# Order of the second norm and the last batches' softmax sums in a one-core transformer block

## Chip, cores and metric

One core of one Trainium2 chip. The metric is the device time of one execution in microseconds (us); lower is better.

## The reference

A transformer layer on x of 8 batches x 128 tokens x 256 features, all in fp32. With a conditioning vector t per batch:

```
ada_rms(x, t, w, tw) = x * rsqrt(mean(x^2) + 1e-6) * (w * (1 + t @ tw.T))
h = ada_rms(x, t, ln1_w, ln1_tw)
q, k, v = h @ Wq.T, h @ Wk.T, h @ Wv.T      # 8 query heads of 32, one k and v head
q, k = rope(q), rope(k)
ctx = softmax(q k^T / sqrt(32)) v           # per batch and head, 128 x 128 scores
x = x + ctx @ Wo.T
h = ada_rms(x, t, ln2_w, ln2_tw)
out = x + (silu(h @ Wg.T) * (h @ Wu.T)) @ Wd.T      # 1024 inner features
```

## The kernel before

Every activation is kept transposed: features on the partitions (two tiles, KT = 2), the 1024 tokens along the free side. The five engines have hand-written queues, and semaphores order them; there is no scheduler. An instruction that waits holds all behind it on its engine.

**Attention** runs over the batches. In step s of TensorE's loop (s = 0 to 7) stand: `scores(s + 1)` (query times key, for the maxima), `scores_t(s)` (transposed scores, to which eight small matmuls, L312, add the negated maxima out of the tile top_t), `values(s - 1)` (L329; four heads at a time: v times probabilities into the left half of a PSUM bank, ones times probabilities into the right half, which gives the softmax sums), a turn of the next rotated queries, a projection, and `turn_top(s + 1)`, a transpose of the cut maxima. ScalarE's step has `exps(s)` in two halves (L497, 128x512 each), copies out of PSUM, `invert_sums(s - 1)` (L502 Ln and L506 Exp of minus it, which gives 1/sum) and `take_top(s + 1)`, the copy of the transposed maxima into top_t (L488). In the profile all ScalarE copies stand at L463, a helper's line. VectorE finds maxima (L681), rotates, and in `norm_ctx(b)` (L687) multiplies the values by the inverse sums. GpSimd cuts the maxima in two fp32r parts (L810, L812).

PSUM has eight banks: r_banks (four, one per group of heads: scores for the maxima in the right halves, transposed scores in the left), x_bank[0] and x_bank[1], y_bank, v_bank. `ctx_bank(b)` says where the values of batch b go: x_bank[1] for odd b, v_bank for even b.

**Second norm, first half** (tokens of batches 0 to 3). At s = 5, behind `values(4)`, TensorE projects their context with Wo (L335) into x_bank[0] and x_bank[1]; VectorE adds the residual (L697); ScalarE squares (L518); GpSimd multiplies by the gain (L826). At s = 6, behind `values(5)`, `sum_squares` (L343) sums the squares over the features into x_bank[0], with a matrix of ones. At s = 7 ScalarE's `root2(0)` takes Ln of it (L525) and Exp of minus half of that (L527), ahead of `exps(7)`. VectorE scales (`scale_h2`, L703), ScalarE rounds the result to fp32r (`cut_h2` into h2_h, L532), and VectorE keeps the rest (`rest_h2` into h2_l, L708).

**MLP.** Each product is made of three fp32r matmuls of 128 x 512 (`three_pass`, L223 to L225): wh times xh, wh times xl, wl times xh, where xh is the rounded part and xl the rest. `gate_up(h, i)` makes gate and up of 128 inner features for a half h of the tokens, `silu` (L539) and `activate` (L717 to L721) form their product and cut it, `down(h, i)` adds it to the x_banks. TensorE's order: `values(6)`, `values(7)`, `gate_up(0, 0)`, `gate_up(0, 1)`, Wo for the late half of the tokens (L335 into y_bank and v_bank), then the rest. ScalarE rounds the weights of chunks 6 to 12 between the first activations; GpSimd forms their rests (L817), then the late half's summed squares, gains and the squares' rest (L832, L826, L836), which TensorE sums at L351 and L352.

What is waited for around the change: `exps(b)` waits for `values(b - 2)`, whose operand it overwrites; `invert_sums(b)` for `values(b)` and, before its Exp, for `norm_ctx(b - 2)`; `values(b)` for `norm_ctx(b - 2)`, which read the same bank; the first gate for h2_h and h2_l of each feature tile; the late Wo for `norm_ctx(7)`.

ScalarE's function tables: one set is loaded by name ahead of attention (L559), which has Exp and Ln; the loads in the MLP (for Silu, Ln and Exp) are not in the code but were added when it was compiled.

Of the kernel before, what the change touches and what calls it, by code (L numbers as in the profile page):

```python
# [11 lines left out]
ACT = mybir.ActivationFunctionType  # L12
# [3 lines left out]
B, S, D = 8, 128, 256  # L16
# [6 lines left out]
KT = D // P  # L23
# [8 lines left out]
SCALE = float(np.float32(1.0) / np.sqrt(np.float32(HD)))  # L32

RG = 4
QT = KT * S
# [34 lines left out]
def block_program(nc, smalls, pos, x_t, tw1, tw2, wqkv, weights, consts, out_t):  # L70
    with ExitStack() as ctx:
# [98 lines left out]
        def half(h):  # L170
            return slice(h * HT, (h + 1) * HT)
# [9 lines left out]
            return x_bank[b % 2 if b < 4 else 0]  # L181

        def ctx_bank(b):
            return x_bank[1] if b % 2 else v_bank

        half_heads = [slice(0, RG // 2), slice(RG // 2, RG)]
# [34 lines left out]
        def _(pe):  # L221
            def three_pass(dst, wh, wl, xh, xl, first=True, last=True):
                pe.matmul(dst, wh, xh, start=first, stop=False)  # L223
                pe.matmul(dst, wh, xl, start=False, stop=False)  # L224
                return pe.matmul(dst, wl, xh, start=False, stop=last)  # L225

            def warm_up(n):
                for _ in range(n):
# [71 lines left out]
            def scores_t(b):  # L300
                if b + 1 == B:
                    pe.wait_ge(top_ready, B)
                    pe.wait_ge(exp_done, B - 1)
                for j in range(RG):
                    pe.matmul(r_banks[:, j, 0:QT], qk_t[row(j), b % 3, 2 * S:3 * S], qk_t[row(j), b % 3, 0:QT],  # L305
                              start=True, stop=False, tile_position=(HD * j, 0))
                pe.wait_ge(toptr_ready, b + 1)
                if b == 0:
                    pe.wait_ge(pick_ready, 1)
                for g in range(KT):  # L310
                    for j in range(RG):
                        mm = pe.matmul(r_banks[:, j, g * S:(g + 1) * S], pick[row(j), g:g + 1].to_broadcast([HD, P]),  # L312
                                       top_t[row(j), b % 2, :], start=False, stop=g == KT - 1, tile_position=(HD * j, 0))
                mm.then_inc(s2_done, 1)

            def values(b):
                pe.wait_ge(exp_done, b + 1)
                if b == 0:
                    pe.wait_ge(ln1_ready, len(ss1_batches))
                elif b == 1:  # L320
                    pe.wait_ge(turned_ready, 2 * 4)
                    pe.wait_ge(v_ready, 4)
                else:
                    pe.wait_ge(ctx_ready, b - 1)
                if b == B - 3:
                    pe.wait_ge(x2_ready, KT)
                for n, w in enumerate((v[:, b, :], ones[:, 0:HD])):
                    for j in range(RG):
                        mm = pe.matmul(ctx_bank(b)[HD * j:HD * (j + 1), n * QT:(n + 1) * QT], w, prob[:, b % 2, j, :],  # L329
                                       start=True, stop=True, tile_position=(0, HD * j))  # L330
                mm.then_inc(vl_done, 1)
# [7 lines left out]
            def sum_squares():  # L339
                pe.wait_ge(x2_ready, 1)  # L340
                for k in range(KT):
                    pe.wait_ge(sq2_ready, k + 1)
                    mm = pe.matmul(x_bank[0][:, :], ones[:, :], square2[:, k, :], start=k == 0, stop=k == KT - 1)  # L343
                mm.then_inc(ss2_done, 1)
# [9 lines left out]
            def gate_up(h, i):  # L354
                n = h * IT + i
                chunk = gate_chunk(i)
                pe.wait_ge(wl_ready, chunk + 1)
                if n == 0:
                    pe.wait_ge(exp_done, B)
                if n >= 2:  # L360
                    pe.wait_ge(g_free, n - 1)
                cols = [slice(k * 2 * P + i % 2 * P, k * 2 * P + i % 2 * P + P) for k in range(KT)]
                for k in range(KT):
                    if i == 0:
                        pe.wait_ge(h2h_ready, KT * h + k + 1)
                        pe.wait_ge(h2l_ready, KT * h + k + 1)
                    mm = three_pass(r_banks[:, n % 2, :], w_h[:, chunk, cols[k]], w_l[:, chunk, cols[k]],
                                    h2_h[:, k, half(h)], h2_l[:, k, half(h)], first=k == 0, last=k == KT - 1)
                mm.then_inc(g_full, 1)
                if n >= 2:  # L370
                    pe.wait_ge(u_free, n - 1)
                for k in range(KT):
                    mm = three_pass(r_banks[:, 2 + n % 2, :], w_h[:, chunk + 1, cols[k]], w_l[:, chunk + 1, cols[k]],
                                    h2_h[:, k, half(h)], h2_l[:, k, half(h)], first=k == 0, last=k == KT - 1)
                mm.then_inc(u_full, 1)
# [39 lines left out]
            for s in range(B):  # L415
                if s + 1 < B:
                    scores(s + 1)
                scores_t(s)
                if s >= 1:
                    values(s - 1)  # L420
                if s == 0:
                    project(3)
                if s + 2 < B:
                    turn_qk(s + 2)
                if s == 0:
                    pe.wait_ge(gain2_ready, KT)
                    first_squares(3)
                if 1 <= s and s + 3 < B:
                    project(s + 3)
                if s == B - 3:  # L430
                    pe.wait_ge(ld_w[0], 16)
                    pe.wait_ge(turned_ready, 2 * B)
                    pe.wait_ge(v_ready, B)
                    pe.wait_ge(ctx_ready, HB)
                    out_project(x_bank[0], 0, 0, wo_done)
                    out_project(x_bank[1], 0, 1, wo_done)
                if s == B - 2:
                    sum_squares()
                if s + 1 < B:
                    turn_top(s + 1)  # L440
            values(B - 1)
# [17 lines left out]
        def _(act_e):  # L459
# [30 lines left out]
            def exps(b):  # L490
                act_e.wait_ge(s2_done, b + 1)
                if b >= 2:
                    act_e.wait_ge(vl_done, b - 1)
                for i, js in enumerate(half_heads):
                    if i == 1 and b + 1 < B:
                        act_e.wait_ge(topb_ready, b + 1)
                    nc.scalar.activation(prob[:, b % 2, js, :], r_banks[:, js, 0:QT], ACT.Exp,  # L497
                                         scale=SCALE).then_inc((expa_done, exp_done)[i], 1)

            def invert_sums(b):  # L500
                act_e.wait_ge(vl_done, b + 1)
                nc.scalar.activation(sum_ln[:, b % 2, :], ctx_bank(b)[:, QT:2 * QT], ACT.Ln).then_inc(ln_ready, 1)  # L502
                act_e.wait_ge(ln_ready, b + 1)
                if b >= 2:
                    act_e.wait_ge(ctx_ready, b - 1)
                nc.scalar.activation(sum_inv[:, b % 2, :], sum_ln[:, b % 2, :], ACT.Exp, scale=-1.0).then_inc(inv_ready, 1)  # L506
# [61 lines left out]
            for s in range(B):  # L568
                if s == B - 2:
                    square_x2(0, 1)  # L570
                if s == B - 1:
                    root2(0)
                exps(s)
                if s + 2 < B:
                    take_qk(s + 2)
                if s == 0:
                    root1(3)
                if s >= 1:
                    invert_sums(s - 1)
                if s == B - 3:  # L580
                    square_x2(0, 0)
                if s + 1 < B:
                    take_top(s + 1)
                cut_weights(CUTS_BY_STEP[s])
            cut_h2(0)
            invert_sums(B - 1)
            for h in range(2):
                for i in range(IT):
                    silu(h, i)
# [14 lines left out]
        def _(dve):  # L604
# [157 lines left out]
            for s in range(B):  # L762
                if s == B - 3:
                    norm_ctx(s - 2)
                if s == B - 2:
                    residual1(0, 1)
                    norm_ctx(s - 2)
                if s + 1 < B:
                    maxima(s + 1)
                if 2 <= s < B - 3:  # L770
                    norm_ctx(s - 2)
                if s == 1:
                    scale_turn(3)
                if s + 3 < B:
                    rotate(s + 3)
                if s == B - 3:
                    residual1(0, 0)
                if s == B - 1:
                    norm_ctx(s - 2)
            scale_h2(0)  # L780
            rest_h2(0)
            norm_ctx(B - 2)
            norm_ctx(B - 1)
            for h in range(2):
                for i in range(IT):
                    activate(h, i)
# [134 lines left out]
```

## Time and profile before

| | us |
|---|---|
| median of 3 runs | 127.42 |
| the runs | 126.92, 127.42, 128.57 |
| profiled execution | 126.87 |
| its span in the profile | 124.9 |
| busy: TensorE matmul, weight load | 117.4, 87.9 |
| busy: VectorE, ScalarE, GpSimd | 75.6, 57.9, 32.5 |

The span is from the first to the last instruction; the 1.97 us around it belong to the execution too. Busy times are the time in which an engine's instructions run; TensorE's matmuls overlap and their ends are modelled, so a busy TensorE is not one at its peak. All starts below are us from the span's start.

### The profile page before, as it was taken

What the parts mean: (1) busy time and instruction counts of PE and PEld (TensorE: products, weight loads), DVE (VectorE), ACT (ScalarE), POOL (GpSimd) and SP (SyncE); (2) the same over time, 40 slices, a digit from 0 to 9 for tenths busy, and PEclk for the clock granted to TensorE, in tenths of its full rate; (3) what the DMA queues carried; (4) which work ended last, traced back from release to release, by engine and by line L of the source; (5) the groups of instructions that cost most, each with busy time, mean ns of one, the idle gap of its engine ahead of it and who ended that gap; (6) DMA issues with size and microseconds to landing.
All of it is one profiled execution on the core that took longest, in us unless ns stands there. A gap on an engine that the chain in (4) does not pass through costs nothing.

```text
span 124.9 us, 2166 instructions
## 1 busy us (share of the span) xinstructions
PE 117.4 (94%) x808; PEld 87.9 (70%) x808; DVE 75.6 (61%) x155; ACT 57.9 (46%) x113; POOL 32.5 (26%) x45
## 2 busy tenths in 40 slices
PE   6989799999999995899999999999999999999990
PEld 6957487666764651784788788788887887878860
DVE  2879795877974625489492928564456453255342
ACT  4395576887766669970443677510111101110100
POOL 1026346325441610099599300000000000000000
PEclk9999999999999999999999999999999999999999
DMA  2899990000000000000000000000400000000004
GB/s 59 241 318 387 391 336 5 0 5 0 3 5 0 0 5 0 0 0 0 0 5 0 0 0 0 0 0 0 168 0 5 0 0 0 0 0 3 0 0 168
DMA packets 5209, 6.57 MB, mean 53 GB/s; under 512 B 720, under 2 KB 3152, under 8 KB 5200
## 3 DMA queue, kind: packets, MB, share of 16 engines
q1 hardware_dynamic: 5056, 6.44, 15.1%
q8 instruction: 6, 0.10, 0.3%
q10 hardware_dynamic: 144, 0.00, 0.1%
q14 instruction: 3, 0.02, 0.1%
HBM read 5.40 MB, written 1.05 MB: 52 GB/s over the span
## 4 chain that ended last, share of the span: by engine, by line
PE 86%; DMA 4%; ACT 3%; DVE 2%; SPq 1%; issue 1%; POOL 0%; DVEq 0%; POOLq 0%
PE r_banks L223 12%; PE r_banks L225 12%; PE r_banks L224 12%; PE x_bank L262 7%; PE x_bank L223 6%; PE x_bank L225 6%; PE x_bank L224 6%; PE r_banks L290 4%; DMA wqkv_s<-in_wqkv 4%; PE x_bank L335 3%; PE y_bank L273 2%; PE r_banks L305 2%; PE v_bank L329 2%; PE x_bank L329 2%; PE x_bank L343 2%; PE v_bank L335 1%
## 5 line engine op out<-in xcount | busy, mean ns | idle before, releaser
L539 ACT ACTIVATE gate<-r_banks 128x512 f32<-128x512 f32 x16 | 9.5, 598 | 38.5 <-PE r_banks L225 38.4
L223 PE MATMUL r_banks<-h_h,w_h 128*128 128x512 f32 x64 | 25.9, 405 | 1.0 <-DVE h_l L708 1.0
L717 DVE TENSOR_TENSOR act<-r_banks,gate 128x512 f32<-128x512 f32 x16 | 11.0, 690 | 23.8 <-PE r_banks L225 20.1
L225 PE MATMUL r_banks<-h_h,w_l 128*128 128x512 f32 x64 | 25.3, 395 | 0.0
L224 PE MATMUL r_banks<-h_l,w_h 128*128 128x512 f32 x64 | 25.1, 393 | 0.0
L817 POOL TENSOR_TENSOR w_l<-w_s,w_h 128x512 fp32r<-128x512 f32 x12 | 16.7, 1407 | 17.0 <-ACT w_h L463 17.0
L223 PEld LDWEIGHTS r_banks<-h_h,w_h 128*128 128x128 f32 x64 | 12.0, 188 | 4.4 <-issue 1.4
L721 DVE TENSOR_TENSOR act_l<-act,act_h 128x512 fp32r<-128x512 f32 x16 | 14.0, 874 | 0.5
L224 PEld LDWEIGHTS r_banks<-h_l,w_h 128*128 128x128 f32 x64 | 12.0, 188 | 3.1 <-issue 0.2
L225 PEld LDWEIGHTS r_banks<-h_h,w_l 128*128 128x128 f32 x64 | 12.0, 188 | 3.1
L223 PE MATMUL x_bank<-act_h,w_h 128*128 128x512 f32 x32 | 12.7, 398 | 0.0
L225 PE MATMUL x_bank<-act_h,w_l 128*128 128x512 f32 x32 | 12.6, 395 | 0.0
L224 PE MATMUL x_bank<-act_l,w_h 128*128 128x512 f32 x32 | 12.6, 392 | 0.0
L681 DVE TENSOR_REDUCE top<-r_banks 128x4 f32<-128x512 f32 (+1 forms) x15 | 10.2, 720 | 2.8 <-issue 1.8
L497 ACT ACTIVATE prob<-r_banks 128x512 f32<-128x512 f32 x16 | 9.4, 596 | 4.9 <-PE r_banks L312 2.5
L262 PE MATMUL x_bank<-wqkv_s,norm 128*128 128x320 f32 x32 | 10.2, 442 | 0.6 <-DMA wqkv_s<-in_wqkv 0.6
L719 DVE CAST act_h<-act 128x512 fp32r<-128x512 f32 x16 | 8.8, 548 | 0.5
L225 PEld LDWEIGHTS x_bank<-act_h,w_l 128*128 128x128 f32 x32 | 6.0, 188 | 1.5
L463 ACT ACTIVATE w_h<-w_s 128x512 fp32r<-128x512 f32 x12 | 7.1, 622 | 0.0
L224 PEld LDWEIGHTS x_bank<-act_l,w_h 128*128 128x128 f32 x32 | 6.0, 188 | 1.5
L262 PEld LDWEIGHTS x_bank<-wqkv_s,norm 128*128 128x128 f32 x32 | 5.4, 190 | 2.2 <-DMA wqkv_s<-in_wqkv 0.8
L223 PEld LDWEIGHTS x_bank<-act_h,w_h 128*128 128x128 f32 x32 | 6.0, 188 | 1.4
(104 smaller groups left out, 167.6 us busy)
## 6 DMA issues: line engine op xcount, KB each, us to landing
w_s<-in_weights SPq DMA_DIRECT2D x13, 256.0 KB, 6.4
x<-in_x_t SPq DMA_DIRECT2D x3, 256.0 KB, 5.4
out_t<-x SPq DMA_DIRECT2D x3, 256.0 KB, 2.0
tw_s<-in_tw SPq DMA_DIRECT2D x2, 256.0 KB, 4.1
wqkv_s<-in_wqkv SPq DMA_DIRECT2D x1, 320.0 KB, 4.8
x<-in_x_t SPq DMA_DIRECT2D x2, 128.0 KB, 2.8
out_t<-x SPq DMA_DIRECT2D x2, 128.0 KB, 1.9
ident<-in_consts SPq DMA_DIRECT2D x1, 64.0 KB, 5.0
```

What stands on the lines that cost most here:

```text
L223: pe.matmul(dst, wh, xh, start=first, stop=False)
L224: pe.matmul(dst, wh, xl, start=False, stop=False)
L225: return pe.matmul(dst, wl, xh, start=False, stop=last)
L262: mm = pe.matmul(qkv_bank(b)[:, 0:QKV], norm[:, k, toks(b)], wqkv_s[:, k, :], start=k == 0, stop=k == KT - 1)
L463: return nc.scalar.activation(dst, src, ACT.Copy)
L497: nc.scalar.activation(prob[:, b % 2, js, :], r_banks[:, js, 0:QT], ACT.Exp, scale=SCALE).then_inc((expa_done, exp_done)[i], 1)
L539: nc.scalar.activation(gate[:, n % 2, :], r_banks[:, n % 2, :], ACT.Silu).then_inc(g_free, 1)
L681: ve.tensor_reduce(top[:, b % 2, js, :], r_banks[:, js, QT:2 * QT].rearrange("p j (g t) -> p j g t", g=KT), AX.X, ALU.max, negate=True).th ...
L717: ve.tensor_tensor(act[:, n % 2, :], r_banks[:, 2 + n % 2, :], gate[:, n % 2, :], ALU.mult).then_inc(u_free, 1)
L719: ve.tensor_copy(act_h[:, n % 3, :], act[:, n % 2, :]).then_inc(acth_ready, 1)
L721: ve.tensor_tensor(act_l[:, n % 3, :], act[:, n % 2, :], act_h[:, n % 3, :].bitcast(F32), ALU.subtract).then_inc(actl_ready, 1)
L817: gp.tensor_tensor(w_l[:, n, :], w_s[:, n, :], w_h[:, n, :].bitcast(F32), ALU.subtract).then_inc(wl_ready, 1)
```

## The change

On TensorE, `sum_squares` moves ahead of `values(5)`. On ScalarE, `root2(0)` moves ahead of `take_top(7)`, the copy of the last maxima (it stood behind it, ahead of `exps(7)`), and the inverse sums of batches 5 and 6 move behind `cut_h2(0)`, to that of batch 7. On VectorE, the context product of batch 5 moves behind `rest_h2(0)`, where those of batches 6 and 7 stand. `values(7)` writes into x_bank[0], the bank of the sum of squares, and waits for the root's Ln, not for the context product of batch 5. The exponentials of batch 7 become one instruction over all four r_banks. The first gate of each half of the tokens issues wh times xh and wl times xh of a feature tile, which need only h2_h, and then waits for h2_l.

```diff
--- before.py
+++ after.py
@@ -181,6 +181,8 @@
             return x_bank[b % 2 if b < 4 else 0]
 
         def ctx_bank(b):
+            if b == B - 1:
+                return x_bank[0]
             return x_bank[1] if b % 2 else v_bank
 
         half_heads = [slice(0, RG // 2), slice(RG // 2, RG)]
@@ -224,6 +226,13 @@
                 pe.matmul(dst, wh, xl, start=False, stop=False)
                 return pe.matmul(dst, wl, xh, start=False, stop=last)
 
+            def first_gate(h, k, dst, wh, wl):
+                pe.wait_ge(h2h_ready, KT * h + k + 1)
+                pe.matmul(dst, wh, h2_h[:, k, half(h)], start=k == 0, stop=False)
+                pe.matmul(dst, wl, h2_h[:, k, half(h)], start=False, stop=False)
+                pe.wait_ge(h2l_ready, KT * h + k + 1)
+                return pe.matmul(dst, wh, h2_l[:, k, half(h)], start=False, stop=k == KT - 1)
+
             def warm_up(n):
                 for _ in range(n):
                     pe.matmul(r_banks[:, 3, 0:P], ones[:, :], ones[:, :], start=True, stop=True)
@@ -320,8 +329,10 @@
                 elif b == 1:
                     pe.wait_ge(turned_ready, 2 * 4)
                     pe.wait_ge(v_ready, 4)
+                elif b < B - 1:
+                    pe.wait_ge(ctx_ready, b - 1)
                 else:
-                    pe.wait_ge(ctx_ready, b - 1)
+                    pe.wait_ge(ln2_ready, 1)
                 if b == B - 3:
                     pe.wait_ge(x2_ready, KT)
                 for n, w in enumerate((v[:, b, :], ones[:, 0:HD])):
@@ -362,10 +373,10 @@
                 cols = [slice(k * 2 * P + i % 2 * P, k * 2 * P + i % 2 * P + P) for k in range(KT)]
                 for k in range(KT):
                     if i == 0:
-                        pe.wait_ge(h2h_ready, KT * h + k + 1)
-                        pe.wait_ge(h2l_ready, KT * h + k + 1)
-                    mm = three_pass(r_banks[:, n % 2, :], w_h[:, chunk, cols[k]], w_l[:, chunk, cols[k]],
-                                    h2_h[:, k, half(h)], h2_l[:, k, half(h)], first=k == 0, last=k == KT - 1)
+                        mm = first_gate(h, k, r_banks[:, n % 2, :], w_h[:, chunk, cols[k]], w_l[:, chunk, cols[k]])
+                    else:
+                        mm = three_pass(r_banks[:, n % 2, :], w_h[:, chunk, cols[k]], w_l[:, chunk, cols[k]],
+                                        h2_h[:, k, half(h)], h2_l[:, k, half(h)], first=k == 0, last=k == KT - 1)
                 mm.then_inc(g_full, 1)
                 if n >= 2:
                     pe.wait_ge(u_free, n - 1)
@@ -416,6 +427,8 @@
                 if s + 1 < B:
                     scores(s + 1)
                 scores_t(s)
+                if s == B - 2:
+                    sum_squares()
                 if s >= 1:
                     values(s - 1)
                 if s == 0:
@@ -434,8 +447,6 @@
                     pe.wait_ge(ctx_ready, HB)
                     out_project(x_bank[0], 0, 0, wo_done)
                     out_project(x_bank[1], 0, 1, wo_done)
-                if s == B - 2:
-                    sum_squares()
                 if s + 1 < B:
                     turn_top(s + 1)
             values(B - 1)
@@ -491,6 +502,9 @@
                 act_e.wait_ge(s2_done, b + 1)
                 if b >= 2:
                     act_e.wait_ge(vl_done, b - 1)
+                if b == B - 1:
+                    nc.scalar.activation(prob[:, b % 2, :, :], r_banks[:, :, 0:QT], ACT.Exp, scale=SCALE).then_inc(exp_done, 1)
+                    return
                 for i, js in enumerate(half_heads):
                     if i == 1 and b + 1 < B:
                         act_e.wait_ge(topb_ready, b + 1)
@@ -568,14 +582,14 @@
             for s in range(B):
                 if s == B - 2:
                     square_x2(0, 1)
-                if s == B - 1:
+                exps(s)
+                if s == B - 2:
                     root2(0)
-                exps(s)
                 if s + 2 < B:
                     take_qk(s + 2)
                 if s == 0:
                     root1(3)
-                if s >= 1:
+                if 1 <= s < B - 2:
                     invert_sums(s - 1)
                 if s == B - 3:
                     square_x2(0, 0)
@@ -583,7 +597,8 @@
                     take_top(s + 1)
                 cut_weights(CUTS_BY_STEP[s])
             cut_h2(0)
-            invert_sums(B - 1)
+            for b in range(B - 3, B):
+                invert_sums(b)
             for h in range(2):
                 for i in range(IT):
                     silu(h, i)
@@ -775,12 +790,10 @@
                     rotate(s + 3)
                 if s == B - 3:
                     residual1(0, 0)
-                if s == B - 1:
-                    norm_ctx(s - 2)
             scale_h2(0)
             rest_h2(0)
-            norm_ctx(B - 2)
-            norm_ctx(B - 1)
+            for b in range(B - 3, B):
+                norm_ctx(b)
             for h in range(2):
                 for i in range(IT):
                     activate(h, i)
```

## Rows read from the trace of the kernel before

**Rows 1.** The page: TensorE's busy tenths and granted clock in the span's 40 slices.

```profile
PE   6989799999999995899999999999999999999990
...
PEclk9999999999999999999999999999999999999999
```

**Rows 2.** All waits of TensorE: us in total, times, longest.

```profile
PE r_banks L223 <- DVE h_l L708: 1.0, 1, 1.0
...
PE x_bank L329 <- ACT prob L497: 0.8, 1, 0.8
```

**Rows 3.** Chain of waits, 41 to 51.5 us: start, us, what.

```profile
42.62 1.00 PE x_bank L329 x16
43.62 1.91 PE x_bank L343 x4
...
49.45 0.70 DVE h_l L708
...
50.29 0.47 PE r_banks L223
```

**Rows 4.** Timeline of ScalarE, 36 to 64 us: start, length, instruction, [idle before].

```profile
42.02 0.63 ACT L518 ACTIVATE square<-x 128x512 f32<-128x512 f32 x1 [0.34 <-DVE x L697]
...
43.45 0.60 ACT L497 ACTIVATE prob<-r_banks 128x512 f32<-128x512 f32 x1 [0.18 <-DVE top L681]
...
45.69 0.28 ACT L463 ACTIVATE top_t<-y_bank 128x128 fp32r<-128x128 f32 x1 [0.92 <-PE y_bank L297]
45.86 0.68 ACT L525 ACTIVATE rstd<-x_bank,eps 128x512 f32<-128x512 f32 x1
46.57 0.63 ACT L527 ACTIVATE rstd<-rstd 128x512 f32<-128x512 f32 x1
47.11 1.07 ACT L497 ACTIVATE prob<-r_banks 128x512 f32<-128x512 f32 x2
48.06 0.39 ACT L502 ACTIVATE sum_ln<-v_bank 128x256 f32<-128x256 f32 x1
...
48.81 1.13 ACT L463 ACTIVATE h_h<-h 128x512 fp32r<-128x512 f32 x2
...
50.68 1.28 ACT L539 ACT_TABLE_LOAD   x1
```

**Rows 5.** Timeline of TensorE, 36 to 64 us.

```profile
46.02 0.45 PE L312 MATMUL r_banks<-top_t,pick 32*128 32x128 f32 x8
...
48.23 0.64 PE L329 MATMUL x_bank<-prob,v 128*32 128x256 f32 x8 [0.77 <-ACT prob L497]
...
55.98 1.88 PE L335 MATMUL y_bank<-ctx_n,w_s 128*128 128x512 f32 x4
```

**Rows 6.** Timeline of VectorE, 36 to 64 us.

```profile
47.24 1.29 DVE L703 TENSOR_TENSOR h<-h,rstd 128x512 f32<-128x512 f32 x2 [2.01 <-ACT rstd L527]
...
50.66 0.42 DVE L687 TENSOR_TENSOR ctx_n<-v_bank,sum_inv 128x256 f32<-128x256 f32 x1
...
53.38 0.69 DVE L717 TENSOR_TENSOR act<-r_banks,gate 128x512 f32<-128x512 f32 x1 [1.97 <-PE r_banks L225]
...
59.47 0.68 DVE L697 TENSOR_TENSOR x<-y_bank,x 128x512 f32<-128x512 f32 x1
```

**Rows 7.** Timeline of GpSimd, 36 to 64 us.

```profile
42.06 1.04 POOL L826 TENSOR_TENSOR h<-x,gain 128x512 f32<-128x512 f32 x1 [0.61 <-DVE x L697]
...
53.17 7.54 POOL L817 TENSOR_TENSOR w_l<-w_s,w_h 128x512 fp32r<-128x512 f32 x5 [8.62 <-ACT w_h L463]
```

**Rows 8.** Timeline of all engines, 68 to 76 us.

```profile
68.61 1.29 POOL L836 TENSOR_TENSOR square_l<-square,square_h 128x512 fp32r<-128x512 f32 x1
...
70.04 1.28 ACT L525 ACT_TABLE_LOAD   x1
...
72.02 0.39 PE L351 MATMUL y_bank<-square_h,ones_r 128*128 128x512 f32 x1
...
73.39 1.28 ACT L527 ACT_TABLE_LOAD   x1
```

## Prediction

> **What bounds the kernel now.** I read the page first. TensorE is busy in nearly every slice and its granted clock is full, 2.4 GHz, in all forty slices [rows 1], so time can come only from instructions taken off TensorE or from holes in its queue. The change removes no matmul; it must live from holes. The view of TensorE's waits lists all of them: two in the stretch of the change, 0.8 us for the exponentials of the last batch and 1.0 us for the rounding rest of the second norm [rows 2]. The chain of waits shows what lies ahead of the second [rows 3]: values of batch 5 (1.00 us), sum of squares (1.91), copy of the maxima, the root's logarithm, exponentials of batch 7, inverse sums of batch 6, rounding of h2, the rest on VectorE, gate. The chain goes through ScalarE there, and ScalarE's own timeline [rows 4] gives the durations. From 50.29 us on TensorE doesn't wait, so what the first gate matmul gains, the end gains, if nothing later falls due too soon.
>
> Upper bound: the two holes are 0.77 us (so the timeline [rows 5]) and 1.0 us [rows 2], 1.77 us together. More can't be had.
>
> **The chain worked out, in times of the profiled execution.**
>
> Step 1, the sum ahead of the values. The matmuls ahead (batch 6's scores) end at 42.62, where the values start in the chain [rows 3]. The sum takes 1.91 us and now starts there: done at 44.53 in place of 45.53. It needs the second square, done at 42.65 [rows 4]; only the second half of its matmuls reads it, some 0.9 us in, so it doesn't wait. The values of batch 5 follow and take the same 1.00 us; the same work stands ahead of the transpose of the maxima, which stays near 45.4 and ends at 45.66. Batch 5's values finish 1.9 us later; their readers are moved behind the rounding, and the exponentials of batch 7, which reuse their operand, start only at 46.6. Cost nothing.
>
> Step 2, the root ahead of the maxima copy. ScalarE ends batch 6's exponentials at 44.05 [rows 4]; the moved inverse sums leave it free. The logarithm runs from 44.57 to 45.25, the root's Exp from 45.28 (0.71 us behind, as in the rows) to 45.91. Before it was done at 47.20, so VectorE's scaling moves from 47.24 [rows 6] to 45.95 and the first half of h2 is ready at 46.64. GpSimd's product with the gain, its other input, is done at 43.10 [rows 7].
>
> Step 3, what is queued behind the root: the copy of the maxima. It was issued at 45.69. Now it comes after the root's Exp, at the distance of the rows (46.57 to 47.11, 0.54 us): 45.82. Loss 0.13. The second half of batch 7's scores starts at 46.15 in place of 46.02 and ends 0.45 us later, 46.60 [rows 5].
>
> Step 4, exponentials of batch 7. They waited for the root on ScalarE (47.11), though the scores had ended at 46.47. Now they start at 46.64. They become one instruction of 128x1024, a shape that this trace lacks. From 0.39 us at 256 columns and 0.60 at 512 [rows 4] comes 0.21 us per 256, so 1.02; the bounds are 0.60 (the 512 row itself) and 1.20 (twice it). I take 1.03, near the pair's 1.07: end 47.67 in place of 48.18, 0.51 us earlier. The fusion is worth only some 0.04; the rest is the root's removal.
>
> Step 5, values of batch 7. They start 0.05 us behind the exponentials [rows 4, 5]: 47.72 in place of 48.23; batch 6's values, 1.00 us from 46.5, are through by 47.6. The bank of the sum has been read by the logarithm by 45.25, so the new wait costs nothing; the old one, for batch 5's context product, would now cost much, because that product is moved back. TensorE is free 1.00 us later, at 48.72.
>
> Step 6, rounding and its rest. The rounding started at 48.81, behind batch 6's inverse (48.06 to 48.81, 0.75 us) [rows 4]. Now it follows the exponentials with the usual overlap of 0.12: 47.55, done 48.17, 1.26 us earlier. The rest on VectorE is done 0.72 us behind, 48.89, as 49.43 to 50.15 before; the second half's rounding at 48.7 and its rest at 49.5.
>
> Step 7, gate. Before, the first matmul needed the rest: 49.45 and 0.70, that is 50.15, and 0.14 us to start, 50.29 [rows 3]. Now the two that read only the rounded part go first. That part is there at 48.17, so the start is TensorE's own queue, 48.72. The matmuls follow each other at some 0.235 us (50.29 to 55.98 is 24 of them [rows 3, 5]); the third, which reads the rest, is due at 49.2 (there 48.89), the fourth needs the second rounded half at 49.4 (there 48.7), the sixth the second rest at 49.9 (there 49.5). No stall. Without the new order it would start at 49.03; this part is worth 0.3.
>
> Sum: 50.29 less 48.72 is 1.57; I keep 1.5 for start-up gaps.
>
> **What becomes late.** Three inverse sums now stand between rounding and gate activation: from 48.57, each 0.75 us apart, the last done at 50.9. The table load follows (before from 50.68, 1.28 us [rows 4]) and ends at 52.2, 0.24 us later than before, though its gate is ready 1.5 us sooner. VectorE's context products end near 51.35 (0.42 us each [rows 6]). The late output projection was at 55.98 [rows 5] and will ask at 54.5: 3.1 us of slack. The third gate, near 57.9, needs the first activation (0.60 us behind the load, 52.8): 5 us. VectorE's first product at 53.38 [rows 6] becomes 52.83, and its late residual, 59.47, some 0.5 earlier; GpSimd's row of weight rests, 53.17 and 7.54 us [rows 7], slides by at most 0.24, where its third result is due at 66. The last of GpSimd's results, the rest of the late squares, was done at 69.90 and read at 72.02 [rows 8]. Even if it slid by 0.24 it would stand at 70.14 against 70.5. I cost all of this at nothing.
>
> **A rule and a row.** ScalarE's first root has no table load around it [rows 4]; the second has 1.28 us ahead of the logarithm and 1.28 again ahead of the Exp [rows 8]. The code loads by name a set ahead of the first and not ahead of the second. The Trainium skill, page "ScalarE: Activation LUTs", section "Table sets: the hidden batching unit", says that ln and then exp need one load, since one set holds both. At the second root this case's trace disagrees: two loads. By the rule the moved root is free of loads, by the second root's rows it could bring two; the named set is still loaded at its new place, so I side with none. The other outcome is the third rival.
>
> **Rivals.**
>
> Less than the full gain (126.1). The fused exponentials cost over 1.2 us, or the copy of the maxima is held longer; every tenth there goes through values 7 to the gate. For it: ScalarE reads across four banks, which no row shows; against: length alone sets the durations of the rows. At 1.8 us for the instruction the gain is 1.5 - 0.8 = 0.7.
>
> The lead is given back later (126.6). ScalarE, VectorE and GpSimd gain 0.5 us or lose 0.24 while TensorE gains 1.5; if one of them falls due, TensorE waits and up to 1.3 us return. Against it: the tightest place has 0.36 us to spare even by the pessimistic count, and between 50.29 and 122 TensorE doesn't wait now.
>
> Slower, by the place of the root (127.4). The copy of the maxima stands behind the root on ScalarE. Up to a sum ready at 44.4 nothing happens; each microsecond after that delays copy, scores, exponentials, values and gate one for one. My sum is ready at 44.53; from about 46.0 the kernel is slower than before. Two table loads would do this: one from 44.05 to 45.33, logarithm to 46.0, one to 47.3, Exp to 47.95, the copy at 47.85 in place of 45.82. That is 2.0 us against 1.5 gained: 126.87 + 0.5. For it: the second root. Against it: no load at the first.
>
> The change doesn't do what it says (126.9): the first gate still waits for the rest, because something else on ScalarE holds the rounding. Against: its queue is in order and each entry is counted above.
>
> **Numbers.** The profiled execution took 126.87 us for a span of 124.9; 1.5 less is 125.37. The median of the runs shown, 127.42, is 0.55 above it, but the fastest, 126.92, agrees with it; I put the forecast at 125.5. Chances: forecast (125.0 to 125.9) 0.72; less than the full gain 0.12; given back 0.07; slower by the root's place 0.04; no effect 0.03; a median lower than any of these 0.02. The lower end: 1.77 off 126.87 is 125.1, and 0.3 for the spread of a median: 124.8. The upper end takes in the partial gains, the runs' own scatter above the profiled one, and touches the slower rival: 127.2. Two per cent is about what a measurement of this kernel can tell from no change: 2.5 us off the median, 124.9, is beyond the holes' 1.77, so faster by over 2% gets 0.07, for scatter and a chip where both shift; slower by over 2% (129.97) 0.02; within, 0.91.
>
> **What the profile after should show.** Sum of squares starting near 42.6, logarithm near 44.6, no table load before the activation; maxima copy near 45.8; one 128x1024 exponential of 1.0 us near 46.6; values of batch 7 near 47.7; rounding near 47.6; first gate matmul near 48.8 with no wait for the rest; TensorE's two waits of 0.8 and 1.0 gone or below 0.2; three inverse sums ending near 50.9; late output projection near 54.5 with no wait for a context product; no new wait of TensorE behind it. The forecast is wrong if the gate starts after 49.3, or if it starts at 48.8 and the span shrinks by under 1 us.

## The result and the profile after

The changed kernel took 125.28 us (median of 4 runs, 125.16 to 125.94) against 127.17 us of the kernel before (median of 4, 126.91 to 128.57) on the same chip: ratio 0.9854, 95% interval 0.9827 to 0.9881. It is faster beyond its interval, and by less than 2%. The medians' 1.9 us is more than the 1.77 us that the two holes of the kernel before could give; the interval, 1.5 to 2.2 us, takes in less than that, and the profiles below say 1.5. The profiled execution took 125.36 us with a span of 123.4, against 126.87 and 124.9.

The waits of TensorE over the whole span, after:

```profile
PE r_banks L238 <- POOL ones L811: 1.0, 1, 1.0
PE y_bank L306 <- POOL top_cut L825: 0.9, 1, 0.9
PE x_bank L271 <- DVE norm L646: 0.9, 1, 0.9
```

This is the whole list: three waits, the last of them over at 15.2 us. The two of [rows 2] are gone. The granted clock is as in [rows 1]:

```profile
PEclk9999999999999999999999999999999999999999
```

The chain of waits after, for the same stretch as [rows 3]:

```profile
42.73 1.91 PE x_bank L354 x4
44.64 1.00 PE x_bank L340 x16
45.64 0.26 PE y_bank L306
45.90 0.65 PE r_banks L314 x8
46.55 0.20 PE r_banks L321 x8
...
46.76 1.03 ACT prob L506
...
47.84 1.07 PE x_bank L340 x16
48.91 0.44 PE r_banks L231
```

Before, this part of the chain ran through nine instructions of ScalarE and VectorE between the sum and the gate. Now it crosses to ScalarE once, for the exponentials (46.76), and the root, the rounding and its rest hang beside it. ScalarE's timeline, beside [rows 4]:

```profile
44.68 0.69 ACT L539 ACTIVATE rstd<-x_bank,eps 128x512 f32<-128x512 f32 x1 [0.53 <-PE x_bank L354]
45.40 0.63 ACT L541 ACTIVATE rstd<-rstd 128x512 f32<-128x512 f32 x1
45.94 0.28 ACT L474 ACTIVATE top_t<-y_bank 128x128 fp32r<-128x128 f32 x1
46.76 1.02 ACT L506 ACTIVATE prob<-r_banks 128x1024 f32<-128x1024 f32 x1 [0.55 <-PE r_banks L321]
47.68 1.14 ACT L474 ACTIVATE h_h<-h 128x512 fp32r<-128x512 f32 x2
...
50.57 0.42 ACT L520 ACTIVATE sum_inv<-sum_ln 128x256 f32<-128x256 f32 x1
51.01 1.28 ACT L553 ACT_TABLE_LOAD   x1
52.30 0.60 ACT L553 ACTIVATE gate<-r_banks 128x512 f32<-128x512 f32 x1
```

The root's logarithm starts 1.18 us sooner, with no table load; the rounding (h_h) 1.13 us sooner. TensorE, beside [rows 5]:

```profile
46.27 0.45 PE L321 MATMUL r_banks<-top_t,pick 32*128 32x128 f32 x8
...
47.84 0.64 PE L340 MATMUL x_bank<-prob,v 128*32 128x256 f32 x8
...
48.84 0.51 PE L231 MATMUL r_banks<-h_h,w_h 128*128 128x512 f32 x1
49.18 0.40 PE L232 MATMUL r_banks<-h_h,w_l 128*128 128x512 f32 x1
49.42 0.40 PE L234 MATMUL r_banks<-h_l,w_h 128*128 128x512 f32 x1
...
54.55 1.88 PE L346 MATMUL y_bank<-ctx_n,w_s 128*128 128x512 f32 x4
```

The gate starts at 48.84 in place of 50.29; its two matmuls on the rounded part (L231, L232) go ahead of the one on the rest (L234), and none waits. The late projection is at 54.55 in place of 55.98, also without a wait. VectorE, beside [rows 6]:

```profile
46.06 1.29 DVE L718 TENSOR_TENSOR h<-h,rstd 128x512 f32<-128x512 f32 x2 [1.95 <-ACT rstd L541]
48.34 1.29 DVE L723 TENSOR_TENSOR h_l<-h,h_h 128x512 fp32r<-128x512 f32 x2 [0.98 <-ACT h_h L474]
...
51.02 0.42 DVE L702 TENSOR_TENSOR ctx_n<-x_bank,sum_inv 128x256 f32<-128x256 f32 x1 [0.30 <-ACT sum_inv L520]
53.00 0.69 DVE L732 TENSOR_TENSOR act<-r_banks,gate 128x512 f32<-128x512 f32 x1 [1.56 <-ACT gate L553]
```

The last context product ends at 51.44, 3.1 us before it is read. The late half's squares, beside [rows 8], in the timeline of all engines:

```profile
67.39 1.29 POOL L849 TENSOR_TENSOR square_l<-square,square_h 128x512 fp32r<-128x512 f32 x1
...
70.58 0.40 PE L362 MATMUL y_bank<-square_h,ones_r 128*128 128x512 f32 x1
```

Done at 68.68, read at 70.58: 1.9 us of room. GpSimd is 1.22 us sooner here, though its row of weight rests started 0.33 us later; before, it stood 1.51 us for ScalarE in the midst of that row. The row before, then after, in GpSimd's timeline:

```profile
62.21 2.73 POOL L817 TENSOR_TENSOR w_l<-w_s,w_h 128x512 fp32r<-128x512 f32 x2 [1.51 <-ACT w_h L463]
```

```profile
53.50 10.23 POOL L830 TENSOR_TENSOR w_l<-w_s,w_h 128x512 fp32r<-128x512 f32 x7 [8.84 <-ACT w_h L474]
```

**How runs are compared below.** The start of attention depends on when loads land: batch 7's first scores (the row L290 before, L299 in the changed kernel) start at 41.15 to 42.25 us in the fourteen profiles of this study, and this moves the end of the span with it. So beside the ratio I give the tail, the span less that start: 124.9 - 41.29 = 83.6 before, 123.4 - 41.40 = 82.0 after. The same for the start of the last matmul, which the rows give to a hundredth, is 121.25 - 41.29 = 79.96 before and 119.82 - 41.40 = 78.42 after: the change takes 1.54 us off. Each such figure is of one profile. Two of the kernels below, three copies more and the named set, came within 0.01 us of 78.42, while their ratios and the changed kernel's, 0.9854, 0.9869 and 0.9885, differ by 0.003; so effects of a few tenths of a microsecond are read from the rows and not from the ratios. The ratios leave out executions more than 1.5% above the fastest of the same kernel; of the ten with the old bank four are left.

### The profile page after: what moved, and what is told of

It reads as the page before. It is cut to its first block, busy times and chain, and to the rows that moved or that the text cites. A ratio compares the mean times of both kernels' runs of the same rounds, so it can differ in the third digit from the quotient of the medians.

```text
span 123.4 us, 2161 instructions
## 1 busy us (share of the span) xinstructions
PE 117.2 (95%) x808; PEld 87.5 (71%) x808; DVE 77.0 (62%) x155; ACT 57.8 (47%) x112; POOL 32.5 (26%) x45
## 4 chain that ended last, share of the span: by engine, by line
PE 88%; DVE 5%; DMA 2%; issue 1%; ACT 1%; POOL 0%; DVEq 0%; POOLq 0%
PE r_banks L226 11%; PE r_banks L225 11%; PE r_banks L227 11%; PE x_bank L271 7%; PE x_bank L226 6%; PE x_bank L225 6%; PE x_bank L227 6%; PE r_banks L299 4%; PE x_bank L340 3%; PE r_banks L314 3%; PE x_bank L346 3%; PE y_bank L282 2%; PE v_bank L340 2%; DMA pos_i<-in_pos 2%; PE x_bank L354 2%; DVE angle L634 1%
## 5 line engine op out<-in xcount | busy, mean ns | idle before, releaser
L225 PE MATMUL r_banks<-h_h,w_h 128*128 128x512 f32 x60 | 24.1, 401 | 0.0
L226 PE MATMUL r_banks<-h_l,w_h 128*128 128x512 f32 x60 | 23.8, 397 | 0.0
L227 PE MATMUL r_banks<-h_h,w_l 128*128 128x512 f32 x60 | 23.6, 393 | 0.0
L225 PEld LDWEIGHTS r_banks<-h_h,w_h 128*128 128x128 f32 x60 | 11.3, 188 | 3.1 <-issue 0.2
L226 PEld LDWEIGHTS r_banks<-h_l,w_h 128*128 128x128 f32 x60 | 11.3, 188 | 2.8 <-issue 0.2
L227 PEld LDWEIGHTS r_banks<-h_h,w_l 128*128 128x128 f32 x60 | 11.3, 188 | 2.7
L511 ACT ACTIVATE prob<-r_banks 128x512 f32<-128x512 f32 x14 | 8.4, 597 | 4.9 <-PE r_banks L321 2.5
L734 DVE CAST act_h<-act 128x512 fp32r<-128x512 f32 x16 | 9.7, 606 | 0.5
```

Source lines behind the costliest of these rows:

```text
L734: ve.tensor_copy(act_h[:, n % 3, :], act[:, n % 2, :]).then_inc(acth_ready, 1)
```

## The experiments

All but the first change the changed kernel. "Tail" is as defined above; 82.0 is the changed kernel's. The last column is the start of the last matmul, counted from batch 7's first scores, less the changed kernel's 78.42.

| what is different | ratio to before [95%] | tail, us | last matmul, us |
|---|---|---|---|
| gate order alone, on the kernel before | 0.9972 [0.9944, 1.0000] | 83.0 | +1.00 (before: +1.54) |
| gate order back | 0.9903 [0.9869, 0.9937] | 82.4 | +0.30 |
| sum back | 0.9971 [0.9946, 0.9996] | 83.0 | +0.97 |
| sum and root back | 0.9925 [0.9892, 0.9958] | 82.4 | +0.42 |
| root back | 0.9926 [0.9892, 0.9960] | 82.6 | +0.58 |
| inverse sums ahead of the rounding | 0.9972 [0.9945, 0.9999] | 83.3 | +1.21 |
| values of batch 7 in the old bank | 1.0085 [1.0028, 1.0143] | 85.9 | +3.84 |
| two exponentials | 0.9907 [0.9878, 0.9935] | 82.1 | +0.06 |
| two table loads at the root | 1.0078 [1.0031, 1.0125] | 85.4 | +3.33 |
| three copies more on ScalarE | 0.9869 [0.9840, 0.9897] | 82.0 | +0.01 |
| eight copies more on ScalarE | 1.0080 [1.0051, 1.0109] | 84.5 | +2.48 |
| named table set at the second root | 0.9885 [0.9855, 0.9915] | 82.0 | 0.00 |

**The gate's order, alone and taken back.** In the kernel before:

```diff
 for k in range(KT):
     if i == 0:
-        pe.wait_ge(h2h_ready, KT * h + k + 1)
-        pe.wait_ge(h2l_ready, KT * h + k + 1)
-    mm = three_pass(...)
+        mm = first_gate(...)      # wh*xh, wl*xh, wait for the rest, wh*xl
+    else:
+        mm = three_pass(...)
```

> The kernel before with only the new order of the first gate (two matmuls on the rounded part, then the wait for the rest). My theory: before, the gate waited only for the rest, 0.7 us behind the rounding; two matmuls of 0.235 us now fit in that wait, so the end comes 0.45 to 0.5 us earlier: ratio to before 0.996. Rival (the rest was all that held the gate): the whole wait of 1.0 us goes, ratio 0.992.

In the changed kernel, the same lines the other way round:

> The changed kernel with the first gate's order of before. My theory: the gate starts with the rest, at 49.2 in place of 48.84, a loss of 0.3 us: ratio to before 0.988 against 0.985 of the change. Rival (the gate order makes the gain, the rest of the change only supplies it): a loss of 1 us or more, ratio 0.993 or above.

TensorE's timeline of the first and TensorE's waits of the second:

```profile
50.25 0.47 PE L229 MATMUL r_banks<-h_h,w_h 128*128 128x512 f32 x1 [0.26 <-ACT h_h L470]
50.56 0.40 PE L230 MATMUL r_banks<-h_h,w_l 128*128 128x512 f32 x1
50.88 0.50 PE L232 MATMUL r_banks<-h_l,w_h 128*128 128x512 f32 x1
```

```profile
PE r_banks L225 <- DVE h_l L716: 0.3, 1, 0.3
```

Alone, the order turns the wait of 1.0 us into one of 0.26 for the rounding, and the third matmul comes just behind the rest: the last matmul comes 0.54 us sooner (0.45 to 0.5 expected). Taken back, a wait of 0.3 for the rest returns and costs 0.30 us (0.3 expected). The ratios are wide, and the first one's interval just reaches 1; the rows decide.

**Sum and root, three ways.** The sum behind the values again:

```diff
 scores_t(s)
-if s == B - 2:
-    sum_squares()
 if s >= 1:
     values(s - 1)
+if s == B - 2:
+    sum_squares()
```

> The changed kernel with the sum of squares behind the values of batch 5 again, the root still ahead of the maxima copy. My theory (root's place: each microsecond of a later sum delays copy, scores, exponentials and values one for one): sum ready 1.0 us later, first gate at 49.8, loss 0.9 to 1.0 us, ratio to before 0.993. Rival (the copy isn't on the path; only the inverse sums' move and the gate order matter): loss below 0.2, ratio 0.986.

TensorE's timeline, then ScalarE's:

```profile
47.02 0.44 PE L321 MATMUL r_banks<-top_t,pick 32*128 32x128 f32 x8 [0.85 <-ACT top_t L474]
```

```profile
45.45 0.69 ACT L539 ACTIVATE rstd<-x_bank,eps 128x512 f32<-128x512 f32 x1 [1.53 <-PE x_bank L354]
...
46.70 0.26 ACT L474 ACTIVATE top_t<-y_bank 128x128 fp32r<-128x128 f32 x1
```

The logarithm waits for the sum until 45.45, the copy goes at 46.70 behind the root, and TensorE stands 0.85 us for it. From the start of batch 7's scores the sum is ready 1.0 us later, and the last matmul comes 0.97 us later: one for one.

Then the root back as well, and the root back alone:

```diff
-exps(s)
-if s == B - 2:
+if s == B - 1:
     root2(0)
+exps(s)
```

> The changed kernel with both the sum and the root at their places of before; the bank, the one exponential, the moved inverse sums and the gate order stay. My theory: the copy goes at 45.8, the root holds the exponentials of batch 7 until 47.2, values 48.3, gate 49.35: loss 0.5 us, less than with the sum moved back alone; ratio to before 0.989. Rival (sum and root are the gain): loss 1.5 us, ratio 0.997 or more.

> The changed kernel with the root behind the maxima copy, ahead of the exponentials of batch 7, the sum still early. My theory: from the start of batch 7's scores the gate comes as in the run with sum and root both back (7.87 us, against 7.44 in the change), since the root's logarithm then starts with the copy at 45.9 whenever the sum is ready; a little more, 8.0, since the transpose ends 0.1 later. Loss 0.5 to 0.6 us, ratio 0.990: an early sum alone is worth nothing. Rival (the early sum has a worth of its own): loss below 0.2, ratio 0.986.

ScalarE's timeline with the root alone back:

```profile
45.72 0.28 ACT L474 ACTIVATE top_t<-y_bank 128x128 fp32r<-128x128 f32 x1 [1.79 <-PE y_bank L306]
45.89 0.68 ACT L539 ACTIVATE rstd<-x_bank,eps 128x512 f32<-128x512 f32 x1
...
47.14 1.00 ACT L506 ACTIVATE prob<-r_banks 128x1024 f32<-128x1024 f32 x1
```

The root stands behind the copy again and holds the exponentials until 47.14, though the sum had been ready for 1.5 us. From batch 7's first scores the gate starts at 8.02 us, against 7.87 with both back and 7.44 in the changed kernel; 8.0 was expected. So at this place of the root the early sum is worth nothing, and costs the 0.16 us (0.58 against 0.42) that TensorE's order brings (step 1 below). And with the sum at its old place the early root costs 0.55 (0.97 against 0.42). Only both together gain.

**The inverse sums ahead of the rounding.**

```diff
-cut_h2(0)
-for b in range(B - 3, B):
+for b in range(B - 3, B - 1):
     invert_sums(b)
+cut_h2(0)
+invert_sums(B - 1)
```

> The changed kernel with the inverse sums of batches 5 and 6 behind the exponentials of batch 7 and ahead of the rounding. My theory: rounding 1.46 us later (49.1), done 49.8, its rest 50.5; the third gate matmul, which reads it, at 50.55 in place of 49.42: loss 1.1 us, ratio to before 0.994. Rival (TensorE's own queue sets the gate, the rounding has that much room): no loss, 0.985.

```profile
50.43 0.47 PE L231 MATMUL r_banks<-h_h,w_h 128*128 128x512 f32 x1 [0.98 <-ACT h_h L474]
```

That is TensorE's timeline: 0.98 us of waiting, now for the rounding itself. It costs 1.21 us; 1.1 was expected.

**The old bank.**

```diff
 def ctx_bank(b):
-    if b == B - 1:
-        return x_bank[0]
     return x_bank[1] if b % 2 else v_bank
...
-elif b < B - 1:
-    pe.wait_ge(ctx_ready, b - 1)
 else:
-    pe.wait_ge(ln2_ready, 1)
+    pe.wait_ge(ctx_ready, b - 1)
```

> The changed kernel with the values of batch 7 in the bank of batch 5 again, so that they wait for batch 5's context product. My theory: that product now ends only behind the rounding's rest, near 50.0, so the values start at 50.05 in place of 47.84 and the gate at 51.1: loss 2.2 us, 0.7 us slower than before, ratio 1.005. Rival (the bank doesn't matter, the values of batch 7 are off the path): loss below 0.3, ratio 0.987.

TensorE's timeline, and the stretches (length; busy time and instructions of TensorE, its weight loads, VectorE, ScalarE, GpSimd; granted clock; DMA share; GB/s):

```profile
50.56 0.64 PE L336 MATMUL x_bank<-prob,v 128*32 128x256 f32 x8 [2.43 <-DVE ctx_n L698]
```

```profile
48.10:50.50 2.40, 0.03 (x4) 0.00 (x0) 1.67 (x3) 2.34 (x7) 0.00 (x0) 1.00 0.00 0
...
51.70:54.80 3.10, 3.10 (x8) 2.43 (x9) 0.42 (x1) 2.34 (x4) 0.00 (x0) 0.50 0.00 0
54.80:57.00 2.20, 2.20 (x11) 1.79 (x10) 0.78 (x2) 1.89 (x4) 1.27 (x2) 0.97 0.00 0
```

The wait is 2.43 us, for the context product, and from batch 7's first scores values and gate come 2.31 us later (2.2 expected). The other 1.5 us is something that I had not expected: behind the wait the granted clock was half, 1.2 GHz, and then full again. In finer stretches it is 0.54 from 51.5 to 51.7 us and 0.68 from 54.8 to 55.0, so it was half for some 3.4 us. The gate's matmuls there follow each other at 0.43 us, in place of 0.235.

This profile is of one of seven executions, out of ten, whose mean granted clock was 0.972 to 0.987; they took 129.43 to 130.90 us. The other three, at 0.995 to 1.00, took 127.61, 128.03 and 128.42. The 21 executions of the kernel before on the same chip at such a clock have a median of 127.31. So at full clock the old bank makes the kernel 0.7 us slower than the one before, as I had expected, and about 1.5 us more comes with the lower clock. The ratio of 1.0085 is of four executions, one of them at 0.987.

**The exponentials in two halves.**

```diff
-if b == B - 1:
-    nc.scalar.activation(prob[:, b % 2, :, :], r_banks[:, :, 0:QT], ACT.Exp, scale=SCALE).then_inc(exp_done, 1)
-    return
```

> The changed kernel with batch 7's exponentials in two halves of 128x512 again. My theory: the pair takes 1.07 us against 1.03, so values and gate come 0.04 us later, which no median shows: ratio to before 0.985. Rival (the one instruction over four banks is a saving or a loss of its own): the gate moves by 0.2 us or more either way.

The pair took 1.08 us against 1.02 for the one, and the last matmul comes 0.06 us later. The ratio is worse than its expectation, and its interval leaves out 0.985; in the profile the whole difference lies ahead of the changed place (batch 7's scores start at 42.25, behind a late load), so I read the rows. What moved the other runs isn't shown.

**Two table loads at the root.**

```diff
-def root2(h):
+def root2(h, loads=False):
+    if loads:
+        nc.scalar.preload_act_table_set(EXP_TABLE)
     act_e.wait_ge(ss2_done, h + 1)
     ...      # Ln
+    if loads:
+        nc.scalar.preload_act_table_set(EXP_TABLE)
     act_e.wait_ge(ln2_ready, h + 1)
     ...      # Exp
...
-        root2(0)
+        root2(0, loads=True)
```

> The changed kernel with a load of ScalarE's function table ahead of the moved root's logarithm and another ahead of its Exp. My theory, as in the rival of the prediction: the first load starts at 44.1 and is half hidden behind the wait for the sum, the second is not; the copy of the maxima goes 2.0 us later and all behind it too: gate 2.0 us later, ratio to before 1.004. Rival (ScalarE has slack there): loss below 0.5 us, ratio below 0.990.

ScalarE's timeline and the stretches:

```profile
43.92 1.28 ACT L536 ACT_TABLE_LOAD   x1
...
45.92 1.28 ACT L543 ACT_TABLE_LOAD   x1
...
47.75 0.26 ACT L474 ACTIVATE top_t<-y_bank 128x128 fp32r<-128x128 f32 x1
```

```profile
46.20:48.00 1.80, 0.10 (x4) 0.00 (x0) 0.12 (x1) 1.79 (x3) 0.00 (x0) 1.00 0.00 0
...
49.00:52.20 3.20, 3.20 (x30) 1.26 (x23) 1.94 (x5) 3.14 (x8) 0.00 (x0) 0.50 0.00 0
52.20:55.00 2.80, 2.80 (x13) 2.30 (x12) 0.74 (x2) 2.74 (x5) 0.00 (x0) 0.96 0.00 0
```

The copy goes at 47.75; counted from batch 7's scores that is 2.06 us later than in the changed kernel, as reckoned. TensorE stands for 1.76 us, and again its clock is at half a little later, from 49.0 to 52.4 us, which makes 2.06 into 3.33. Here too seven of ten executions had a lower mean clock (0.987; 128.41 to 129.34 us); the three at 1.00 took 127.87, 127.94 and 128.02, 0.6 us more than the 127.31 of the kernel before, where the prediction had 0.5.

**More work on ScalarE behind the rounding.** Three copies, and eight:

```diff
 cut_h2(0)
+for n in range(3):      # or 8
+    copy(unused[n], w_s[:, 1, :])      # target written short: parts of square and norm
 for b in range(B - 3, B):
     invert_sums(b)
```

> The changed kernel with three more copies of 128x512 on ScalarE (about 0.5 us each, 1.6 us in all, results not used) between rounding and inverse sums. My theory: everything on ScalarE, VectorE and GpSimd behind it slides by 1.6 us; the late output projection has 3.1 us of room and the rest of the late squares, done at 68.7 and read at 70.6, has 1.9: no loss, ratio to before 0.986. Rival (the lead is given back when those engines are late): loss 1 us or more.

> As the run with three copies, with eight (about 4.2 us). My theory: now both rooms are used up: the late output projection waits for batch 7's context product at 55.6, a stall of 1.0 us, and the rest of the late squares comes at 72.9 against 71.6 then, another 1.3: loss about 2.3 us, ratio to before 1.004. Rival (only the first is a deadline): loss 1.0 us.

With three, 1.57 us, nothing: the last matmul is within 0.01 us, and the rest of the late squares is done at 70.14, 0.3 us before it is read. With eight, 4.2 us, TensorE's waits have two new rows behind attention:

```profile
PE y_bank L362 <- POOL square_l L851: 1.0, 1, 1.0
...
PE y_bank L346 <- DVE ctx_n L704: 1.0, 1, 1.0
```

1.0 for batch 7's context product at the late projection and 1.0 for the rest of the late squares. Counted from batch 7's first scores the late projection starts 1.11 us later than in the changed kernel and the sum of the late squares another 1.30, 2.41 in all, where 1.0 and 1.3 were expected; the last matmul comes 2.48 us later.

**The set loaded by name at the second root.**

```diff
 if h == 0 and i == 4:
+    nc.scalar.preload_act_table_set(EXP_TABLE)
     root2(1)
```

> The changed kernel with the set that has Ln and Exp loaded by name ahead of the second root (late half of the tokens). My theory: the trace shows one load there in place of two, the rounding of the late half comes 1.3 us earlier, and the time is the same, since TensorE doesn't wait for it: ratio to before 0.985. Rival (two loads stay): same time, both loads in the trace. Rival (this was on the path): up to 1 us gained.

```profile
68.98 1.28 ACT L615 ACT_TABLE_LOAD   x1
71.63 0.69 ACT L539 ACTIVATE rstd<-y_bank,eps 128x512 f32<-128x512 f32 x1 [1.37 <-PE y_bank L363]
72.35 0.63 ACT L541 ACTIVATE rstd<-rstd 128x512 f32<-128x512 f32 x1
```

One load, then logarithm and Exp back to back. From batch 7's scores the late rounding comes 1.28 us sooner (31.96 against 33.24 us), and the last matmul comes at the same time.

## Why the prediction was right, point by point

**The time.** 125.37 by the sum, 125.5 put down, 125.28 measured; the profiled execution took 125.36. The runs' ratio says 1.9 us (1.5 to 2.2), the profiles 1.5 of span and 1.54 at the last matmul; the sum had 1.57, and 1.5 after rounding down. That the sum and the median meet so closely has some luck in it: the profiles' starts and the runs' medians both vary by several tenths. The gate's start, 9.00 us behind batch 7's first scores before and 7.44 after, shows the 1.56 without that.

**Step 1** was off by a small term. Sum ready at 44.64 (expected 44.53, and the profile starts 0.11 later): right. But, by the chain, the transpose of the maxima ended at 45.90, not at 45.66; 0.13 of it is left when the start is taken off. The same instructions in another order took 0.13 us more; why isn't shown.

**Step 2** was right: Exp of the root from 45.40, scaling at 46.06, both 0.11 or 0.12 behind the reckoned times, which is the start.

**Step 3** had the right size and the wrong cause. Batch 7's second half of scores started at 46.27, as reckoned (46.15 and 0.11). I put the 0.13 of loss down to the copy's wait behind the root. The chain after goes through the transpose and the first half of the scores (45.64, 45.90), and with the root back behind the copy the second half starts at the same distance from batch 7's first scores, 46.05 - 41.18 = 4.87 us, as in the changed kernel, 46.27 - 41.40 = 4.87. Before it was 46.02 - 41.29 = 4.73. So the loss belongs to TensorE's new order, step 1, and the root costs the copy nothing that counts: the two tie.

**Step 4**: one exponential of 1.02 us (expected 1.03), the fusion worth 0.06 (expected 0.04), the bulk from the root's place: root back costs 0.6. **Step 5**: values at 47.84 (47.72 and 0.11); the old bank makes a wait of 2.4. **Step 6**: rounding at 47.68 (47.55 and 0.11); ahead of it the inverse sums cost 1.2. **Step 7**: gate at 48.84 (48.72 and 0.11) without a wait; the order's worth 0.3 expected, 0.30 measured.

**What becomes late.** The table load ended 0.33 us later than before (0.24 reckoned) and the activation came at 52.30. VectorE's late residual was to come 0.5 us sooner and came 0.33 later (59.80 against 59.47); its first product was 0.38 sooner, but the cast behind it (L734) took 1.35 us in place of 0.65, which I don't explain. Nothing waited for it. The room at the late projection was 3.1 us as stated, that of the late squares 1.9, where the pessimistic count had 0.36: it had the direction wrong, since GpSimd's own wait of 1.51 us in the row of weight rests went away. It was for ScalarE's rounding of weights, which stands behind an activation that waits for TensorE, and which came at 60.07 us in place of 61.51. Copies of 1.57 us hid in these rooms and of 4.2 us did not. This is shown, not only argued: the lead isn't given back because these rooms are there.

**The rivals.** Less than the full gain: no, the instruction's length decides, not the four banks. The slower one, by the root's place, didn't come, but its mechanism holds: the sum 1.0 us later costs 1.0, and two loads put the kernel behind the one before. I had priced them at 0.5 us above the kernel before; at full clock it was 0.6, and over all ten executions the median was 128.6, with 1.3 us in the profile that come with the fall of the clock, which I had left out. The page "ScalarE: Activation LUTs", section "Table sets: the hidden batching unit", of the Trainium skill says that ln and exp share one load; with the set named in the code the second root has one, so the rule holds there, and the two loads of [rows 8] are a matter of which sets were loaded, not of the two functions.

The parts can't be added: taken back one at a time they cost 0.30 (gate order), 0.97 (sum), 0.58 (root), 1.21 (inverse sums), 3.84 (bank) and 0.06 us (two exponentials), 7 in all, for a gain of 1.54. Taking back the sum, the inverse sums or the bank alone costs much of the gain or more than all of it; sum and root are each a loss without the other, and the one exponential hardly counts. The dear ones are dear because the other moves stay: the old bank's wait is for a product that the change itself moved back.

## What to carry to other kernels

Write down, for each place where the bound engine waits, the queue of the engine that it waits for, in order, and take out of it what has a later deadline; then check each moved entry against its own deadline and give a reused buffer an owner that is free by then. Expect such moves to come in sets, and try the set before judging a member: half of one can be slower than none. Compare profiles from an anchor just ahead of the change, since the start varies by more than a small change is worth.

## What was not expected of the hardware

TensorE's granted clock fell from 2.4 to 1.2 GHz behind its longer waits. In the profiled executions a wait of 2.43 us (old bank) and one of 1.76 us (two loads) were each followed by some 3.4 us at half clock, which began about 1 us after work had begun again. Behind waits of 0.85 us (sum back), 0.98 us (inverse sums ahead) and two of 1.0 us far apart (eight copies) it stayed full there. So these two cost more than themselves: 3.84 us for a gate 2.31 us late, and 3.33 for a copy 2.06 us late.

It doesn't fall each time: in both kernels seven of ten executions had a mean granted clock of 0.97 to 0.99, and three did not. And the kernel before has it too. In the comparisons of this study 14 of its 68 executions had a mean clock of 0.983 to 0.985, 11 of them on one chip, where their median was 129.04 us against 127.31 for the others; the changed kernel's 4 executions and the 72 of the other ten variants were all at 0.995 or more. Whether its fall too lies behind its two holes, 0.77 and 0.99 us with 1.1 us of work between them, no trace shows, since its one profile is at full clock; what decides whether the clock falls was not tried.
